# A gather engine that also builds one-hot matrices: two tiles of each turn move to GpSimd, and a tile that nobody reads is set in the attention

**Profile.** One profiled execution on the slowest core, in us unless ns is written; L12 is line 12 of the kernel. 1 busy time (PEld: TensorE's weight loads), 2 busy tenths in 40 slices (PEclk: granted clock), 3 DMA queues, 4 the chain that ended last, 5 costly groups with the idle time before them and its releaser, 6 DMA issues.

```text
span 12317.2 us, 141202 instructions
## 1 busy us (share of the span) xinstructions
PE 9372.8 (76%) x48612; PEld 4967.8 (40%) x48612; DVE 5692.7 (46%) x18837; ACT 688.6 (6%) x2111; POOL 8921.0 (72%) x8640
## 2 busy tenths in 40 slices
PE   0089997587887878878788787787877878888888
PEld 0089997122223222232222322223223246666666
DVE  6178886234334343343433434334343345555555
ACT  0023332000000000000000000000000010000000
POOL 3678888776777767777677676776777747777777
PEclk5555555898998989989899899998999975566665
DMA  9983333798998989989999899998999955544554
GB/s 395 386 260 64 69 69 46 272 389 316 387 389 315 388 318 387 389 317 388 329 374 389 312 387 349 354 388 315 388 371 334 387 178 151 136 132 135 134 134 116
DMA packets 1722567, 3491.10 MB, mean 283 GB/s; under 512 B 820288, under 2 KB 836067, under 8 KB 1721846
## 3 DMA queue, kind: packets, MB, share of 16 engines
q1 hardware_dynamic: 1145060, 2896.46, 63.8%
q0 software_dynamic: 379456, 296.48, 11.2%
q10 hardware_dynamic: 197330, 289.05, 6.5%
HBM read 3177.87 MB, written 303.14 MB: 283 GB/s over the span
## 4 chain that ended last, share of the span: by engine, by line
DMA 46%; POOL 27%; issue 9%; PE 8%; ACTq 5%; DVE 4%; ACT 1%; SPq 0%; POOLq 0%; DVEq 0%
DMA arena<-dense 44%; POOL arena L1486 13%; POOL arena L1471 11%; ACTq L1495 5%; PE banks L1946 3%; POOL dense L1460 3%; DVE arena L1673 2%; PE banks L1977 2%; PE banks L1947 1%; DMA arena<-node_rows,src_idx 1%; ACT arena L1504 1%; DVE arena L1688 1%; DVE arena L1687 1%; PE banks L2021 1%; PE banks L1996 1%
## 5 line engine op out<-in xcount | busy, mean ns | idle before, releaser
L1471 POOL DMA_INDIRECT arena<-node_rows,src_idx x5880 | 5611.9, 954 | 2180.9 <-issue 1715.4
L1977 PE MATMUL banks<-arena,u_sb 128*64 128x512 f32 x19600 | 5083.2, 617 | 1195.9 <-DMA arena<-dense 1175.8
L1977 PEld LDWEIGHTS banks<-arena,u_sb 128*64 128x64 f32 x19600 | 1177.9, 138 | 4449.7 <-DMA arena<-dense 3489.8
L1752 DVE TENSOR_TENSOR arena<-banks,arena 128x104 f32<-128x104 f32 (+20 forms) x1030 | 260.0, 257 | 4447.9 <-PE banks L1996 4384.9
L1486 POOL DMA_INDIRECT arena<-kv_rows,src_idx x1568 | 1639.9, 1046 | 589.4 <-issue 477.7
L1460 POOL DMA_INDIRECT dense<-arena x980 | 1634.1, 1667 | 590.0 <-issue 253.3
L1737 DVE TENSOR_SCALAR arena<-banks,rel,w_tab 128x128 f32<-128x128 f32 x5880 | 1964.7, 405 | 166.4 <-DVE u_sb L1767 100.5
L1946 PE MATMUL banks<-arena 128*128 128x98 f32 x3136 | 1141.0, 467 | 695.6 <-ACT arena L1504 695.6
L1996 PE MATMUL banks<-arena 128*64 128x128 f32 x11760 | 943.8, 300 | 643.4 <-DMA arena<-node_rows,src_idx 388.3
L1946 PEld LDWEIGHTS banks<-arena 128*128 128x128 f32 x3136 | 849.1, 331 | 703.7 <-ACT arena L1504 703.6
L1996 PEld LDWEIGHTS banks<-arena 128*64 128x64 f32 x11760 | 728.1, 149 | 931.0 <-issue 741.8
(11 more groups left out here) (166 smaller groups left out, 5313.6 us busy)
## 6 DMA issues: line engine op xcount, KB each, us to landing
arena<-dense SPq DMA_DIRECT2D x4900, 512.0 KB
dense<-blank ACTq DMA_DIRECT2D x5, 50176.0 KB, 341.0
arena<-in_dst_dram SPq DMA_DIRECT2D x195, 512.0 KB
arena<-node_rows,src_idx POOLq DMA_INDIRECT x5880
arena<-in_edge_attr_dram SPq DMA_DIRECT2D x195, 256.0 KB
u_sb<-key_rows SPq DMA_DIRECT2D x25, 1280.0 KB, 7.4
u_sb<-in_edge_weight_dram SPq DMA_DIRECT2D x25, 1280.0 KB, 10.9
arena<-key_rows SPq DMA_DIRECT2D x24, 1280.0 KB
```

What stands on the lines that cost most here:

```text
L1471: gp.indirect_dma_start(out=rows_in[:, n % ROWS, s, :], out_offset=None, in_=node_rows[k % 2], in_offset=bass.IndirectOffsetOnAxis(ap=src_ ...
L1977: last = mm(banks[h * D:(h + 1) * D, g, :], u_sb[:, j * D:(j + 1) * D], ring[:, u % SLOTS, h * 512:(h + 1) * 512], start=m < GROUPS, stop= ...
```

**Timings so far.**

| what | value |
| --- | --- |
| median of 3 runs | 12320.8 us (12316.5 to 12324.01) |
| profiled execution, its own time | 12319.02 us |
| its span in the trace | 12317.2 us |
| TensorE (PE) busy | 9372.8 us (76%) |
| GpSimd (POOL) busy | 8921.0 us (72%) |
| VectorE (DVE) busy | 5692.7 us (46%) |
| ScalarE (ACT) busy | 688.6 us (6%) |
| chain that ended last | DMA 46%, POOL 27%, issue 9%, PE 8% |
| DMA engines busy, 2100 to 9600 us (steps) | 96% |
| DMA engines busy, 9600 to 12317 us (mostly attention) | 55% |

**Task.**

```python
def _L0_gnn_ref(feat, edge_weight, src, dst):
    ...
    wn = w * inv_sqrt_out[s] * inv_sqrt_in[d]
    feat_0 = feat
    def step(h, _):
        agg = jax.ops.segment_sum(h[s] * wn[:, None], d, num_segments=n)
        return ((1.0 - ALPHA) * agg + ALPHA * feat_0, None)
    h, _ = jax.lax.scan(step, feat, None, length=K)      # K = 10
    return h

def _L1_gnn_ref(x, edge_attr, edge_index, ...):
    ...
    score = Kh[src] * Qh[dst] * inv_sqrt_d * Eh
    score = jnp.exp(jnp.clip(score.sum(-1, keepdims=True), -5.0, 5.0))
    msg = Vh[src] * score
    wV = jax.ops.segment_sum(msg, dst, num_segments=n)
    return wV.reshape(n, H * D)

x = _layernorm(x + _L0_gnn_ref(x, edge_weight, src, dst))
x = _layernorm(x + _L1_gnn_ref(x, edge_attr_64, edge_index, ...))
```

**Change tried.** In the steps, VectorE builds the one-hots of the first four tiles of a turn, and GpSimd builds those of the last two, right after it has issued the six gathers of the same turn. GpSimd's one-hots have seven buffers, as the gathered rows have, and read their column numbers from SBUF, where VectorE reads them from PSUM. Their room comes from the ring, which has 17 slots in place of 18. In the attention, GpSimd sets a tile of 128 x 768 numbers to zero after the eight gathers of each turn; nothing reads that tile, and the only wait in front of it is for the setting of the turn before.

```diff
-SLOTS = 18
+SLOTS = 17
 ROWS = 7
 DENSE_ITERS = 84
+POOL_HOTS = 2
+SPACER = 768
...
+    spacer = sb("spacer", [P, SPACER])
...
-    hot = carve(2, TPI, P)
+    hot = carve(2, TPI - POOL_HOTS, P)
+    pool_hot = carve(ROWS, POOL_HOTS, P)
...
     # run_pool, steps, after the six gathers of turn n
+                for c in range(POOL_HOTS):
+                    t = DENSE_TILES + (i + 1) * TPI - POOL_HOTS + c
+                    last = pool.tensor_scalar(pool_hot[:, n % ROWS, c, :], iota_f[:, :], rel[:, t:t + 1], w_tab[:, t:t + 1], ALU.is_equal, ALU.mult)
+                last.then_inc(pool_hot_made, 1)
...
     # run_pool, attention, after the eight gathers of turn a
+            if a:
+                pool.wait_ge(spaced, a)
+            pool.memset(spacer[:, :], 0.0).then_inc(spaced, 1)
...
     # run_dve, hot_windows
-            for s in range(TPI):
+            for s in range(TPI - POOL_HOTS):
...
     # run_pe, steps
+                    pe.wait_ge(pool_hot_made, n + 1)
                     for s in range(TPI):
                         h, o = s % 2, OFF[i][s // 2]
-                        last = mm(win[h * D:(h + 1) * D, o:o + P], rows_in[:, n % ROWS, s, :], hot[:, n % 2, s, :],
+                        c = s - (TPI - POOL_HOTS)
+                        last = mm(win[h * D:(h + 1) * D, o:o + P], rows_in[:, n % ROWS, s, :], hot[:, n % 2, s, :] if c < 0 else pool_hot[:, n % ROWS, c, :],
```

More of the change, by code:

```diff
@@ L1230, in fast @@
     hot_made = sem("hot_made")
+    pool_hot_made = sem("pool_hot_made")
     scattered = sem("scattered")
@@ L1266, in fast @@
     steps_done = sem("steps_done")
+    spaced = sem("spaced")
     ones_row = sem("ones_row_x1")
```

**Forecast.** GpSimd was taken to bound steps and attention: 12321 us plus some 410 for one-hots in the steps and 100 counted for the attention's tile (150, part coming back), about 12830 us; 8 times in 10 between 12480 and 13020.

**After the run.** Change in run time: +10.6%.

The change made the kernel slower: 13637.75 us (median of 8 runs, 13628.07 to 13642.15) against 12327.87 us before on the same chips. The ratio is 1.106, 95% interval 1.105 to 1.108. The two profiled spans, 13621.6 and 12317.2 us, differ by 1304 us.

A forecast was written before the change was run, and what follows sets the result against it.

The forecast's parts named there:

- What bounds the steps: Steps: they end on GpSimd, about 733 us of a 779 us step, though the dense stream keeps DMA 96% busy.
- the slack: Steps: GpSimd's only slack is its waiting for TensorE, 323.9 us, 32 a step, taken off the added work.
- The price of the one-hots: Steps: two one-hots cost GpSimd 0.75 us a turn, 73 us a step; less slack some 41, 410 in all.
- The tile of the attention: Attention: setting 768 columns takes GpSimd about 0.76 us, 150 us over 196 turns; 100 counted after part comes back.
- the return: Attention: part of the tile's 150 us comes back if gathers shorten where the tile takes VectorE's disturbance; 100 counted.
- The way to the other side: Whole kernel: one-hots fit GpSimd's issue gaps and slack, dense stream sets steps, tile cancels, 12270 us; faster by over 0.2% 0.13.

**Why the prediction missed the size.**

**The main cause.** Each of the two one-hots of a turn takes GpSimd 804 ns, 1560 us in all, where it had 324 us of slack, so it now sets the pace of the steps. With only these two operations added to the kernel before, written where nobody reads them, the kernel took 13506 us against 12329; with the change whole but a 223 ns setting of the same two tiles in place of the one-hots, it took 12441 us. Nothing else in the change of the steps costs much: they grew by 1225 us, and by 1213 with the unread one-hots alone.

**What bounds the steps: the slack was right, the engine in front was not.** The forecast said that the steps end on GpSimd, and took 32 us a step of waiting for TensorE off the price as its only slack (323.9 us in ten steps). In the kernel before they ended mostly on the dense stream: TensorE waited 1175.8 us for it and 388.3 us for gathers, and between 3000 and 9000 us the chain that ended last lay on the stream for 68% and on gathers for 19%, with GpSimd close behind. Because the sum took the slack off, this did it no harm. With 360 us of cheap operations added, the steps grew by only 17 us, as the waits shrank by 255 us and the issue time by 77. With the one-hots themselves, 1560 us, the waits went to zero and the steps grew by 1225 us.

**The price of the one-hots: the step that failed.** "An operation on 128 x 128 took it 292 ns; with a longer form and a gap I estimate 0.75 us a turn." The two operations measured 1.59 us. The gather behind them starts after 0.16 us of issue in place of 0.30, but takes 1.02 us in place of 0.95, and GpSimd's turn grew from some 7.5 to 9.09 us, by 1.6. The forecast's own sum with 1.6 us a turn would have been 157 us a step less the slack of 32, that is 125, and 122 was measured. The 292 ns came from a select that ran once at the start, the nearest operation by shape but not by kind: on the same 128 x 128 numbers the runs show 0.20 us for a setting, 0.29 for a copy, 0.45 for multiply-and-add and 0.81 for compare-and-multiply. The range was built around the same price, so its upper end of 13020 us was far too low. A better anchor stood in the profile of the kernel before, VectorE's own row for the very operation, 405 ns:

```profile
L1737 DVE TENSOR_SCALAR arena<-banks,rel,w_tab 128x128 f32<-128x128 f32 x5880 | 1964.7, 405 | 166.4 <-DVE u_sb L1767 100.5
```

Two of them would have been 0.81 us a turn even at VectorE's speed, above the 0.75 that the forecast counted for GpSimd. The Trainium skill, in "GPSIMD Engine Reference", section "Key points", says that for elementwise work VectorE is about twice as fast; by that rule a one-hot would take GpSimd about 0.81 us, an estimate, and the trace agrees with 804 ns. That is one operation only, and VectorE read its column numbers from PSUM.

**The tile of the attention: right in size, partly by luck.** The forecast took 0.76 us for one setting, 150 us in all, of which 50 would come back. The setting took 758 ns, and the tile alone made the kernel 100 us slower (12429 against 12329 us). The reason given for the return, gathers that VectorE disturbs less, was the smaller part of it. 27 us are issue time that the next gather is spared, which the forecast did not count. 14 us are shorter gathers, less than the differences between kernels with one and the same attention (means of 1022, 1033 and 1046 ns, up to 37 us in all). VectorE does disturb the gathers, as the last section shows, but the tile changed little in that: 194 of them were stretched to 1603 ns on average before, and 196 to 1525 with the tile alone.

**The way to the other side: wrong.** It had the one-hots fit into GpSimd's gaps and slack. The gaps are not free time: a one-hot behind a gather saves only part of one gap of 0.30 us, and the slack was 324 us where 1560 were needed. That VectorE has a third less to do in its one-hots (1340 us for 3920 of them, where 5880 took 1965) gained nothing that could be seen: the steps took 9016 us, and 9005 with VectorE building all six and GpSimd's two unread.

**The slower TensorE and the emptier DMA queues** that the profile after shows are consequences. With the unread one-hots alone, the ring at its full 18 slots, TensorE's mean granted clock in the steps was the same 0.82, and with the cheap setting and the shorter ring it was back at 0.94.

**What stays open.** The unread one-hots (1177 us) and the tile (100 us) add up to 1277 of the 1310 us between the medians. The 33 us left may be the hand-over, for which the traces of the steps leave 11 us, or differences in the attention's gathers: with the unread one-hots alone these took 37 us less than before, though nothing there had changed. No run separates them. Nor is it shown why a gather of the steps has a median of 955 ns in three of the six kernels (the one before, the tile alone, the cheap setting) and of 944 to 947 in the others.

**What to carry to other kernels.**

Before work moves to an engine, price it there by that very operation, not by another of the same shape: on GpSimd the same 128 x 128 numbers cost 0.20 to 0.81 us by what was done to them. Compare that price with the engine's slack in the stage, read from what it waits for: here 360 us of added work cost only 17, as 255 us of waiting and 77 of issue went, and 1560 us came out as 1225. Slack also says that something else sets the pace so far, here the dense stream, and that this changes once the slack is used up. An engine with a low share of busy time (VectorE, 46%) gives nothing back when its load is taken off if the end is not waiting for it.

**What the runs showed of the hardware.**

In the kernel with single GpSimd operations in a row behind its last gather, three were stretched in one round: 0.58 to 0.96 us (from 12278.20), 0.64 to 1.16 (from 12279.24) and 0.45 to 1.36 (from 12281.82). The timeline of VectorE in the same kernel at that time:

```profile
12277.61 1.09 DVE L1836 TENSOR_TENSOR u_sb<-u_sb,arena 128x896 f32<-128x896 f32 x1
12278.73 1.17 DVE L1837 TENSOR_TENSOR arena<-u_sb 128x896 f32<-128x896 f32 x1
12279.94 1.09 DVE L1838 TENSOR_REDUCE arena<-arena 128x14 f32<-128x896 f32 x1
...
12281.85 1.09 DVE L1843 TENSOR_TENSOR u_sb<-u_sb,arena 128x896 f32<-128x896 f32 x1
```

Each of the three ran beside a product or difference of two tiles in SBUF on VectorE; the GpSimd operation that started under the reduction (0.60 us, from 12280.50) kept its time. The Trainium skill, in "SBUF — State Buffer", section "Who interferes with whom", says that a VectorE instruction with two SBUF inputs contends with a GpSimd instruction that reads SBUF, and that a reduction never does; these rows agree.

Issuing a gather can be stretched the same way. In the attention of the kernel after, a gather of 1.44 us in place of 0.95 starts while VectorE compares two tiles in SBUF (until 11507.95):

```profile
11506.72 1.23 DVE L1865 TENSOR_TENSOR arena<-arena 128x1024 f32<-128x1024 int32 x1 [2.32 <-PE banks L2084]
...
11507.33 1.44 POOL L1497 DMA_INDIRECT arena<-kv_rows,src_idx  x1 [0.30 <-issue]
```

The trace of the kernel before shows it over the whole attention. Of the 1,568 gathers, 194 start during that comparison and take 1603 ns on average, and 119 start during the product for the messages, also of two tiles in SBUF, and take 1065 ns. The other 1,255 take 958 ns; the 138 of them that start under the comparison with one input in PSUM stay between 951 and 965 ns. The 313 disturbed ones hold 139 of the 142 us by which the attention's gathers exceed 955 ns each. In the steps of the kernel after, GpSimd's one-hots stayed between 787 and 822 ns beside VectorE's one-hots, which read one tile from PSUM.
